# x read ahead of the small weights, and a quarter of the feature squares taken by VectorE

**Profiler page.** One profiled execution on the slowest core, in us unless ns is written; L12 is line 12 of the kernel. 1 busy time (PEld: TensorE's weight loads), 2 busy tenths in 40 slices (PEclk: granted clock), 3 DMA queues, 4 the chain that ended last, 5 costly groups with the idle time before them and its releaser, 6 DMA issues.

```text
span 419.1 us, 9299 instructions
## 1 busy us (share of the span) xinstructions
PE 335.3 (80%) x2196; PEld 293.6 (70%) x2197; DVE 263.7 (63%) x1099; ACT 277.2 (66%) x885; POOL 167.5 (40%) x241
## 2 busy tenths in 40 slices
PE   0732999999999999999962149989899999999600
PEld 0621777877778878787842049988899999999500
DVE  0589854558686888879568888565444444444145
ACT  1261943697989697878575526868788888988500
POOL 4000000000000181817277736888666665677600
PEclk9985899999896989698985558999999999999955
DMA  3999979999999999993921131233222222221189
GB/s 84 366 425 423 409 267 415 425 418 421 424 421 418 393 412 420 389 399 113 413 91 51 45 75 55 78 91 97 81 81 66 76 63 76 64 78 58 47 289 312
DMA packets 35212, 97.76 MB, mean 233 GB/s; under 512 B 5890, under 2 KB 20352, under 8 KB 26848
## 3 DMA queue, kind: packets, MB, share of 16 engines
q1 hardware_dynamic: 30720, 87.87, 54.9%
q0 software_dynamic: 4448, 9.39, 6.3%
HBM read 85.23 MB, written 12.01 MB: 232 GB/s over the span
## 4 chain that ended last, share of the span: by engine, by line
PE 70%; DVE 12%; DMA 8%; SPq 3%; issue 3%; ACT 2%; DVEq 0%; POOL 0%; POOLq 0%
PE ps L596 24%; PE ps L708 15%; PE ps L698 15%; PE ps L608 4%; DMA raw<-in_adjT 3%; PE ps L619 3%; PE ps L618 3%; DMA x<-in_x_rows 3%; PE ps L563 2%; PE ps L642 2%; PE ps L687 2%; DMA yplane<-planes 1%; DVE mask L1034 1%; PE ps L634 1%; DVE x L1639 1%
## 5 line engine op out<-in xcount | busy, mean ns | idle before, releaser
L596 PE MATMUL ps<-mask,g 128*128 128x512 f32 x448 | 116.2, 420 | 0.5 <-ACT mask L896 0.5
L596 PEld LDWEIGHTS ps<-mask,g 128*128 128x128 f32 x448 | 90.1, 204 | 20.8 <-ACT mask L896 0.8
L493 POOL TENSOR_TENSOR still<-nhalf 128x1 f32<-128x1 f32 x79 | 18.9, 239 | 197.2 <-DVE slot L1374 168.8
L932 ACT ACTIVATE hT<-ps,w1c 128x128 f32<-128x128 f32 x284 | 81.0, 368 | 12.9 <-PE ps L698 11.4
L698 PE MATMUL ps<-xsT,w1c 128*128 128x128 f32 x568 | 76.7, 279 | 4.7 <-issue 4.7
L508 POOL DMA_INDIRECT disp<-xrow,slot x64 | 71.7, 1120 | 18.3 <-issue 18.0
L708 PE MATMUL ps<-w,hT 128*128 x568 | 75.3, 276 | 0.2 <-issue 0.2
L515 POOL DMA_INDIRECT planes<-ys,yid x71 | 70.4, 992 | 12.3 <-issue 11.9
L1034 DVE TENSOR_SCALAR mask<-raw 128x2048 fp32r<-128x2048 int32 x57 | 69.1, 1221 | 9.6 <-PE ps L596 5.8
L698 PEld LDWEIGHTS ps<-xsT,w1c 128*128 128x128 f32 x568 | 70.2, 194 | 5.7 <-issue 5.6
L708 PEld LDWEIGHTS ps<-w,hT 128*128 128x128 f32 x568 | 68.9, 192 | 0.6 <-issue 0.4
(11 more groups left out here) (235 smaller groups left out, 492.6 us busy)
## 6 DMA issues: line engine op xcount, KB each, us to landing
raw<-in_adjT SPq DMA_DIRECT2D x64, 1024.0 KB, 10.3
xs<-disp SPq DMA_DIRECT2D x71, 65.0 KB
yplane<-planes SPq DMA_DIRECT2D x16, 256.0 KB, 5.5
x<-in_x_rows SPq DMA_DIRECT2D x4, 512.0 KB, 9.0
xT<-in_xT SPq DMA_DIRECT2D x4, 512.0 KB, 9.4
w1b<-in_w SPq DMA_DIRECT2D x1, 2048.0 KB, 9.5
w<-in_w SPq DMA_DIRECT2D x1, 2048.0 KB, 13.4
out<-x SPq DMA_DIRECT2D x8, 256.0 KB, 5.7
```

The lines of the kernel that those rows point to most:

```text
L596: m = mmul(ps[par][:], g[:, k, HALF * h + a, :], edges[:, a], start=(h == 0 and a == 0 and k == 0), stop=(h == 1 and a == HALF - 1 and k = ...
L932: m = act.activation(hT[:, j % 4, k * P:(k + 1) * P], ps[j % 2][:, k * P:(k + 1) * P], ACT.Gelu, bias=w1c[:, j % 4, H + k:H + k + 1])
```

**Starting point.**

| what | us |
|---|---|
| median of 3 runs | 418.9 (418.26 to 420.06) |
| the profiled execution | 420.84, its span 419.1 |
| TensorE busy | 335.3 (80% of the span) |
| VectorE busy | 263.7 (63%) |
| ScalarE busy | 277.2 (66%) |
| squares of the feature tiles, ScalarE, 32 with their sums | 8.3, one about every 0.26 |
| attention products, 448 and 64 | 116.2 for the 448 |
| first attention product starts | 49.99 |

**Reference program.**

```python
x_ln = (x - mean) / sqrt(var + eps)
y = x_ln[:, 1:]
logx = arccosh(clip(x_ln[:, :1], 1 + 1e-7)) * y / norm(y)
Wx = logx @ W_gcn                      # features; their row norms enter expmap0 / logmap0
h_in = logmap0(proj(expmap0([0, Wx])))
h = h_in @ W_att
e = h @ a[:F] + (h @ a[F:]).T
att = softmax(where(adj > 0, e, -9e15), axis=1)
h_prime = att @ h
...
```

**Patch.** SyncE issues the four quarters of x first, and then the four of xT. ScalarE's queue issues the small weights, and two of them, of 127 rows, are split in 112 and 15 rows. VectorE's statistics of x are laid around its copies of the weight products, and all copies of logits come behind the statistics. The squares of tiles 24 to 31 are taken from PSUM by `bn_stats` on VectorE; ScalarE keeps 24 tiles, in another order with its roots. The first two masks come later in VectorE's program.

```diff
+EVEN = DC // 16 * 16
+BY_ACT = 24
...
-            sp.dma_start(waT[:], waT_in).then_inc(s_small, 16)
-            sp.dma_start(a2[:], a2_in).then_inc(s_small, 16)
-            sp.dma_start(wgT[0:DC, :], wgT_in).then_inc(s_small, 16)
-            sp.dma_start(waq[0:DC, 0:D], wa_in).then_inc(s_small, 16)
-            sp.dma_start(vraw[:, 0:DC], wg_in).then_inc(s_small, 16)
             for c in range(4):
                 sp.dma_start(x[:, CH * c:CH * c + CH, :], x_rows[:, CH * c:CH * c + CH, :]).then_inc(s_x[c], 16)
+            for c in range(4):
                 sp.dma_start(xT[:, 1024 * c:1024 * (c + 1)], xT_in[:, 1024 * c:1024 * (c + 1)]).then_inc(s_xT[c], 16)
...
-            pe.wait_ge(s_small, 16 * 5)
+            pe.wait_ge(s_small, 16 * 7)
...
-            pe.wait_ge(s_fca, NT)
+            pe.wait_ge(s_fca, BY_ACT)
...
         @block.scalar
         def _(act):
+            act.dma_start(waT[:], waT_in).then_inc(s_small, 16)
+            act.dma_start(a2[:], a2_in).then_inc(s_small, 16)
+            for rows in (slice(0, EVEN), slice(EVEN, DC)):
+                act.dma_start(wgT[rows, :], wgT_in[rows, :]).then_inc(s_small, 16)
+                act.dma_start(waq[rows, 0:D], wa_in[rows, :]).then_inc(s_small, 16)
+            act.dma_start(vraw[:, 0:DC], wg_in).then_inc(s_small, 16)
...
-            square_features(0, 16)
+            square_features(0, 4)
             functions(st, s_va, 1, s_av, *root(vec[:, 3:5, :], vec[:, 0:2, :]))
-            square_features(16, 24)
+            square_features(4, 12)
             functions(st, s_va, 2, s_av, *root(vec[:, 7, :], vec[:, 6, :]))
-            square_features(24, NT)
+            square_features(12, 16)
             functions(st, s_va, 3, s_av, (vec[:, 8, :], vec[:, 8, :], ACT.Ln, {}))
+            square_features(16, BY_ACT)
             functions(st, s_va, 4, s_av, *root(vec[:, 5, :], vec[:, 2, :]))
...
+            def square_sums():
+
+                by_dve = slice(BY_ACT, NT)
+                for i in range(BY_ACT // 4, NT // 4):
+                    v.wait_ge(s_ft, i + 1)
+                    for t in range(4 * i, 4 * i + 4):
+                        st.did(v.bn_stats(bn[:, t, :], ps[i][:, t % 4 * P:t % 4 * P + DC]))
+                    take_logits(i)
+                st.settle()
+                st.did(STT(out=vt[:, 1, by_dve], in0=bn[:, by_dve, 1], scalar=float(EV), in1=bn[:, by_dve, 1], op0=ALU.mult, op1=ALU.mult))
+                st.did(STT(out=vt[:, 2, by_dve], in0=bn[:, by_dve, 4], scalar=float(OD), in1=bn[:, by_dve, 4], op0=ALU.mult, op1=ALU.mult))
+                st.step(TT(vec[:, 19, by_dve], bn[:, by_dve, 2], bn[:, by_dve, 5], ALU.add))
+                st.step(TT(vt[:, 1, by_dve], vt[:, 1, by_dve], vt[:, 2, by_dve], ALU.add))
+                st.step(TT(vec[:, 19, by_dve], vec[:, 19, by_dve], vt[:, 1, by_dve], ALU.add))
...
+            def statistics(t0, t1):
+                v.wait_ge(s_x[t0 // CH], 16)
+                for t in range(t0, t1):
+                    st.did(v.bn_stats(bn[:, t, :], x[:, t, 1:D]))
+
+            statistics(0, CH)
             v.wait_ge(s_pw, 1)
             v.tensor_copy(waq[0:DC, D:G], ps[0][0:DC, 0:1]).then_inc(s_pwc, 1)
+            statistics(CH, CH + CH // 2)
             v.wait_ge(s_pw, 2)
...
             v.wait_ge(s_pwc, 2)
             st.did(v.tensor_copy(wpost[:, 0:D], vraw[:, P:P + D]))
+            statistics(CH + CH // 2, 2 * CH)
             v.wait_ge(s_pw, 3)
             v.tensor_copy(vc[:], ps[0][:, 0:256]).then_inc(s_pwc, 1)
...
-            for c in range(4):
-                v.wait_ge(s_x[c], 16)
-                for t in range(CH * c, CH * c + CH):
-                    st.did(v.bn_stats(bn[:, t, :], x[:, t, 1:D]))
-                    if t % CH == CH - 1 and c > 0:
-                        take_logits(2 * c - 2)
-                        take_logits(2 * c - 1)
+            statistics(2 * CH, 3 * CH)
+            statistics(3 * CH, NT)
             st.settle()
...
-            take_logits(6)
-            take_logits(7)
+            take_logits(0)
+            take_logits(1)
             v.wait_ge(s_va, 1)
             v.wait_ge(s_av, 1)
...
-            make_mask(0, 0, True)
+            for i in range(2, 4):
+                take_logits(i)
             v.wait_ge(s_va, 2)
             v.wait_ge(s_av, 2)
             newton(st, vec[:, 7, :], vec[:, 6, :], vt[:, 0, :])
             TT(vec[:, 8, :], vec[:, 24, :], vec[:, 7, :], ALU.add).then_inc(s_va, 1)
             st.did(v.reciprocal(vec[:, 26, :], vec[:, 4, :]))
-            make_mask(0, 1, True)
+            for i in range(4, 6):
+                take_logits(i)
+            square_sums()
+            make_mask(0, 0, True)
             st.settle()
             v.wait_ge(s_av, 3)
             st.step(TT(vec[:, 15, :], vec[:, 8, :], vec[:, 26, :], ALU.mult))
-            v.wait_ge(s_fca, NT)
+            make_mask(0, 1, True)
+            v.wait_ge(s_fca, BY_ACT)
             TS(vec[:, 2, :], vec[:, 19, :], NORM2_MIN, None, ALU.max).then_inc(s_va, 1)
```

More of the change, by code:

```diff
@@ L1010, in _ @@
             TS(center[:], ident[:], -1.0 / D, None, ALU.add).then_inc(s_cdve, 1)
[L1011 to L1020, removed]
             def take_logits(i):
@@ L1036, in _ @@
             EV, OD = D // 2, DC - D // 2
-            for c in range(4):
-                v.wait_ge(s_x[c], 16)
-                for t in range(CH * c, CH * c + CH):
+            def statistics(t0, t1):
+                v.wait_ge(s_x[t0 // CH], 16)
+                for t in range(t0, t1):
                     st.did(v.bn_stats(bn[:, t, :], x[:, t, 1:D]))
-                    if t % CH == CH - 1 and c > 0:
-                        take_logits(2 * c - 2)
-                        take_logits(2 * c - 1)
+            statistics(0, CH)
+            v.wait_ge(s_pw, 1)
+            v.tensor_copy(waq[0:DC, D:G], ps[0][0:DC, 0:1]).then_inc(s_pwc, 1)
+            statistics(CH, CH + CH // 2)
+            v.wait_ge(s_pw, 2)
+            v.tensor_copy(vraw[:, DC:P], ps[0][:, D:G]).then_inc(s_cdve, 1)
+            v.tensor_copy(vraw[:, P:P + D], ps[0][:, 0:D]).then_inc(s_pwc, 1)
+            st.did(v.tensor_copy(wpost[:, D:G], ident[:, 0:1]))
+            v.wait_ge(s_pwc, 2)
+            st.did(v.tensor_copy(wpost[:, 0:D], vraw[:, P:P + D]))
+            statistics(CH + CH // 2, 2 * CH)
+            v.wait_ge(s_pw, 3)
+            v.tensor_copy(vc[:], ps[0][:, 0:256]).then_inc(s_pwc, 1)
+            statistics(2 * CH, 3 * CH)
+            statistics(3 * CH, NT)
             st.settle()
```

**Estimate beforehand.** The opening was taken as bound by transfers, then by a VectorE/ScalarE ping-pong to 32.03 us. A gain of 7.5 us less a loss of about 7.2 left about 0.3 gained: 418.6 us, range 415.0 to 422.0.

**Effect.** Change in run time: +1.4%.

The changed kernel takes 425.48 us (median of 4 executions, 424.27 to 429.12) against 418.97 for the kernel before (4 executions): a ratio of 1.0143 with a 95% interval of 1.0101 to 1.0186, so about 6 us slower. The profiled execution took 424.27 us with a span of 422.4 us, against 420.84 and 419.1 before; it is the fastest of its four, and the profiled one of before is slower than that kernel's median, so the two traces show only 3.3 us of the difference.

A forecast was written before the change was run, and what follows sets the result against it.

The forecast's parts named there:

- the landing of the small weights: Opening: the small weights, issued beside x, were put at 8.5 us (6 to 11.5), against 11.42 before.
- The largest term of the sum: Opening: statistics of x's second half end at 15.6 us instead of 23.14, a gain of 7.5 us.
- way to the other side: Opening: weights share engines with x and xT, land no earlier than 11.42; statistics end 18.5, kernel about 421.5; slower: 0.24.
- x lands at about 11 us: Opening: x, issued 6.06 us earlier and no longer alternating with xT, lands at about 11 us.
- the statistics end 3.8 + 3.3 us after the weights: Opening: second-half statistics stand behind the weights' last copy, so 8.5 + 3.8 + 3.3 = 15.6 us.
- The loss on the chain: VectorE's chain up to the last root's request, at 32.03 us before: longer by about 7.2 us in sum.
- The first root: VectorE's chain: this root now waits for the first logits and four squares of 0.26 us, about 1.6 us more.
- The second: VectorE's chain: the second root waits for four squares, its wait no longer filled by a mask, 0.9 us more.
- Behind the third request: VectorE's chain: eight statistics, five small sums, four copies of logits and two masks with no wait to hide them, 4.7 us.
- the attention passes on the shift of its head: Attention: TensorE waits only 0.5 us, so it passes on whatever shift the opening hands it; loads shift too.
- the same sum: Whole kernel: gain of 7.5 us at the statistics against about 7.2 us lost on the chain, net about 0.3 gained.

**Why the prediction was wrong.**

The main cause: the way from the end of VectorE's statistics of x to its request for the last root from ScalarE, for the norms of the features, became 6.0 us longer (14.9 us instead of 8.9), and the loads that should have paid for it paid 1.7 us in the trace and nothing that the medians can show. With the loads of before put back and the new program of VectorE and ScalarE kept, the kernel took 1.0145 times the old time, the same as the whole change (1.0143).

The step that failed is the landing of the small weights: "The small weights, now beside x, I put at 8.5 (6 to 11.5)." They landed at 14.63 us in the changed kernel's trace and at 16.7 us in two other kernels with the same loads. The largest term of the sum hangs on it, 7.5 us gained at the end of the statistics, of which 1.67 were measured; no row gave the 8.5. The prediction's way to the other side named the right mechanism, sharing the engines with x and xT, and said "no earlier than the old 11.42", but it priced the case at 11.42 itself, as if the old order were the worst. In the old order the weights were issued first and x only after them; in the new one all of x and xT (4 MB) is issued by 5.1 us and the last of the weights by 4.7. With x, xT and the first pieces of adj held back until the weights had landed, each of the small transfers took 1.6 to 2.1 us instead of 4.5 to 10.3, the weights were in at 5.59 us, and the kernel stood at 1.0064.

By the Trainium skill, "DMA: Bandwidth & Descriptors", section "Queues, rings and completion order", every DMA engine takes turns between the queues that have work for it, a packet at a time. The measured 1.8 us for the last of the weights alone, against 10.3 beside SyncE's queue, agrees in direction; the size does not follow from it.

That x lands at about 11 us was right within 1 us: with issues from 0.79 to 2.2 us and 7.9 us as the longest way to landing it was all in by about 10, an estimate, and after its first quarter nothing waited for it. That the statistics end 3.8 + 3.3 us after the weights was right for the changed kernel, where they ended 6.84 us after them. Because the second half stands behind the weight copies in VectorE's program, an early x could not help: a late weight holds it. The rule needs x to be there first. With x held back it failed: VectorE took its first statistics only at 10.46 us and the first weight copy behind them, and the statistics ended 13.9 us after the weights.

The loss on the chain, forecast as 7.2 us: right in mechanism, 1.2 us too large. The first root: forecast 1.6, measured 1.39 (from its request to VectorE's next step 2.16 us instead of 0.77). The second: forecast 0.9, measured 0.77 (1.82 instead of 1.05). Behind the third request, a logarithm, up to the request of the last root: forecast 4.7, measured 3.83 (5.49 instead of 1.66). The sum is 5.99 us. Two parts were then moved alone, with the old loads: the roots put ahead of the squares brought the request 2.0 us earlier, VectorE's squares left out brought it 2.27 us earlier. What is left, about 1.6 us by subtraction, most of it the two masks, was not taken off the way in any run. A part of the overestimate comes of pricing operations by their full durations: the first mask starts at 33.85 and lasts 1.23 us, and the next operation starts at 34.99.

That the attention passes on the shift of its head: right in the main. The 4.3 us by which the request was late were 3.6 at the first attention product and 3.0 at the last load of adj. TensorE waited 1.5 us there instead of 0.5. The reason given, that TensorE hardly waits, is not the whole: in three other kernels (the loads of before put back, the same without VectorE's squares, and x held back) TensorE waited 4.7 to 5.1 us, at a granted clock of 1.00 (2.4 GHz) between 120 and 170 us, and the last load was late by 1.2 to 1.9 us less than the request, as in the changed kernel (1.3). In that stretch the DMA share was 1.01 in every kernel.

With the gain and the loss as measured the same sum gives 418.9 - 1.7 + 6.0 = 423.2 us, which is still 2.3 under the measured median of 425.5. The landing at 16.7 us in two other kernels would add 2.05; whether it did so in the changed kernel's own executions that were not profiled is possible and not shown.

The thought that the reload of adj, which starts 5.4 us later than before, was the cause is refuted. With the first two masks moved ahead of VectorE's squares it started 0.64 us sooner than in the changed kernel, 2.7 us sooner when counted from the weights, which landed late. The last load of adj and the end of the span still came 2.0 and 2.1 us later, as the request did (2.08). The ratio was 1.0134.

**What to carry to other kernels.**

A second queue saves the time of issuing, not of landing: here the issue of the last of the weights ended 2.1 us earlier, and it landed 3.2 us later. Put the small transfers that start a chain of products ahead of the bulk. Keeping the bulk back until they have landed made them quick here (5.59 us), but it pays only if nothing that waits for the bulk stands ahead of their use; here eight statistics of x did. When statistics or squares are moved between engines, count what the engines did in the idle time that the old order used: in the kernel before sixteen of ScalarE's squares ran at no cost while VectorE waited for x and worked on it, and two masks ran in the waits for ScalarE; in the new order much of this stands on the chain. Early data is worth nothing to an operation that stands in program order behind something that is late.

**What the runs showed of the hardware.**

- A transfer of 63.5 KB took 1.8 to 1.9 us from issue to landing with only the other small weights beside it. The last of the weights took 10.3 to 12.0 us (the latter in two other kernels with these loads) while 4 MB and then 6 MB in large pieces stood on another queue; the first, issued 3.5 us earlier, took 4.5 us.
- The landing of the last weights wandered between single executions of three kernels with the same loads: 14.63, 16.68 and 16.69 us. With the weights issued first it stayed within 0.3 us in four kernels: 11.32, 11.42, 11.44 and 11.62.
- Issuing was slow behind transfers of 127 rows: in the kernel before the second of them took 1.76 us of SyncE and the transfer behind it 2.92 us. With 112 and 15 rows and from ScalarE's queue, two changes that were not separated, the same issues took 0.33 to 1.36 us over the kernels. By the Trainium skill, "DMA: Bandwidth & Descriptors", section "Why a DMA increments its semaphore by 16 and not by 1", 127 rows all go to one engine, where a multiple of 16 goes to sixteen. The shorter issues agree with it; which engine carried what is not shown.
- `bn_stats` of 128 x 127 from PSUM cost what it costs from SBUF: 0.87 us for four from the one, 0.86 to 0.87 from the other.
